# One program block for all stages, with an accumulating store of scaled expert rows

## The diff under test

All stages stand in one block, so no barrier separates them. A routed row carries its weight in one more column (`ROW = D + 2`), and its row number is that of the original row. ScalarE scales each expert row by its weight, and the indirect store adds it into `expert_sum`, zeroed early in the first stage. GpSimd copies row numbers and weights one tile ahead, and a tile's stores wait until those of the tile before have landed. The second expert product uses a 512-wide matmul against high and low parts of W2 side by side and a 256-wide one, with the two halves of PSUM added by VectorE. Padding is written one unit earlier, with larger writes; the loads and bias adds of the residual move from the end into the expert stage, onto GpSimd; the output stage reads the sum and no longer weighs.

```diff
-    yk = nc.dram_tensor("expert_rows", [K2 * S, D], F32).ap()
+    acc = nc.dram_tensor("expert_sum", [S + PADS, D], F32).ap()
...
+        block = keep.enter_context(nc.Block())
...
-            block = ctx.enter_context(nc.Block())
...
+                        if i == 4:
+                            for at, n in ((0, S // P), (S, PADS // P)):
+                                sp.dma_start(acc[at:at + n * P, :].rearrange("(p a) d -> p a d", p=P),
+                                             trow[:, 0, 0, 0:D].unsqueeze(1).to_broadcast([P, n, D])).then_inc(acc_zeroed, 16)
...
-                    elif it == ("place", NH - 1, 0):
+                    elif it == ("place", NH - 2, 0):
+                        sp.wait_ge(pad_ready, 1)
                         sp.wait_ge(counted, 1)
                         for e in range(E):
...
-                            sp.dma_start(xs[bass.ds(r, TS + P), :].rearrange("(p a) d -> p a d", p=P),
-                                         pad[:].unsqueeze(1).to_broadcast([P, TS // P + 1, ROW])).then_inc(padded, 16)
+                            sp.dma_start(xs[bass.ds(r, 2 * TS), :].rearrange("(b p a) d -> p b (a d)", p=P, b=2),
+                                         pad.rearrange("p a d -> p (a d)").unsqueeze(1).to_broadcast(
+                                             [P, 2, 2 * ROW])).then_inc(padded, 16)
...
-                        if u == NH:
+                        if u == NH - 1:
                             pool.wait_ge(padded, 16 * (E + 1))
...
+                sp.wait_ge(pv_done, chunk0[NT])
                 sp.dma_start(b1s[0][:], b1d[0]).then_inc(in_b[0], 16)
                 sp.dma_start(b2s[0][:], rows_bcast(b2[0], P)).then_inc(in_b[0], 16)
+                sp.wait_ge(tables, 1)
+                sp.wait_ge(scattered, 16 * K2 * NT)
+                sp.dma_start(xr[0][:], xs[0:TS, :].rearrange("(a q) d -> q a d", q=P)).then_inc(in_x[0], 16)
...
-                def store(t, p, head):
+                def rows_meta(t, p):
                     pool.wait_ge(in_x[p], 16 * (half(t) + 1))
+                    pool.tensor_copy(wrow[p][:], xr[p][:, :, D + 1])
                     pool.tensor_copy(eidx[p][:], xr[p][:, :, D]).then_inc(idx_done, 1)
+
+                def store(t, p):
+                    if t >= 1:
+                        pool.wait_ge(e_stored, 32 * t)
+                    if t < NTILES - 1:
+                        rows_meta(t + 1, 1 - p)
                     pool.wait_ge(idx_done, t + 1)
-                    pool.wait_ge(e_out, t + 1)
+                    pool.wait_ge(e_scaled, t + 1)
                     for s in range(2):
                         pool.indirect_dma_start(
-                            yk, bass.IndirectOffsetOnAxis(ap=eidx[p][:, s:s + 1], axis=0), esb[p][:, s, :], None,
-                            bounds_check=K2 * S - 1, oob_is_err=False).then_inc(e_stored[p], 16)
+                            acc, bass.IndirectOffsetOnAxis(ap=eidx[p][:, s:s + 1], axis=0), esb[p][:, s, :], None,
+                            bounds_check=S + PADS - 1, compute_op=ALU.add).then_inc(e_stored, 16)
+
+                def residual(t):
...
+                    elif 10 <= t < 10 + NH:
+                        h = t - 10
...
+                        pool.tensor_tensor(xt, xt, bo[:].unsqueeze(1).to_broadcast([P, 2, D]),
+                                           ALU.add).then_inc(xb_done, 1)
...
+                def scale(t, p):
+                    act.wait_ge(idx_done, t + 1)
+                    act.wait_ge(e_out, t + 1)
+                    for s in range(2):
+                        r = nc.scalar.activation(esb[p][:, s, :], esb[p][:, s, :], ACT.Copy, scale=wrow[p][:, s:s + 1])
+                    r.then_inc(e_scaled, 1)
...
-                                last = mm3(pe, ps_e[p][s][:, 0:D], [m[:, h, s * P:(s + 1) * P] for m in midT],
-                                           [w[:, h, :] for w in w2[p]], h == 0, h == HC - 1)
+                                mh, ml = (m[:, h, s * P:(s + 1) * P] for m in midT)
+                                pe.matmul(ps_e[p][s][:], mh, w2[p][:, h].rearrange("q k d -> q (k d)"),
+                                          start=(h == 0), stop=False)
+                                last = pe.matmul(ps_e[p][s][:, 0:D], ml, w2[p][:, h, 0, :], start=False,
+                                                 stop=(h == HC - 1))
...
                     for s in range(2):
                         r = dve.tensor_tensor(esb[p][:, s, :], ps_e[p][s][:, 0:D], b2s[p][:], ALU.add)
+                    r.then_inc(e_half, 1)
+                    dve.wait_ge(e_half, t + 1)
+                    for s in range(2):
+                        r = dve.tensor_tensor(esb[p][:, s, :], ps_e[p][s][:, D:2 * D], esb[p][:, s, :], ALU.add)
                     r.then_inc(e_out, 1)
```

More of the change, by code:

```diff
@@ L165, in build_kernel @@
     NTILES = (K2 * S + E * (TS - 1)) // TS
-    ROW = D + 1
-    NOWHERE = 1.0e6
+    ROW = D + 2
+    PADS = TS
     SCALE = 1.0 / float(D) ** 0.5
@@ L259, in build_kernel @@
             PT = [[sb(f"PT{p}{k}", [P, CH], F32R) for k in "hl"] for p in range(2)]
-            xn = [sb(f"xn{p}", [P, 2, D], F32) for p in range(2)]
+            xn_all = sb("xn", [P, 2, 2, D], F32)
+            xn = [xn_all[:, p] for p in range(2)]
+            pad = xn_all[:].rearrange("p a t d -> p (a t d)")[:, 0:PADS // P * ROW].rearrange("p (a d) -> p a d", d=ROW)
             xres = [sb(f"xres{p}", [P, D], F32) for p in range(2)]
@@ L268, in build_kernel @@
             Wi = [sb(f"Wi{k}", [P, DC, GW], F32R) for k in "hl"]
-            pad = sb("pad", [P, ROW], F32)
+            pad_i = sb("pad_i", [P, PADS // P], I32)
             b1_rows = sb("b1_rows", [P, P], F32)
@@ L359, in build_kernel @@
             padded = sem("padded")
+            acc_zeroed = sem("acc_zeroed")
+            pad_ready = sem("pad_ready")
             b1_in = sem("b1_in")
             b1_stored = sem("b1_stored")
-            block = ctx.enter_context(nc.Block())
             N_W = 6
@@ L435, in _ @@
                 sp.wait_ge(b1_stored, 16)
+                sp.wait_ge(acc_zeroed, 32)
             @block.gpsimd
@@ L460, in _ @@
                                    pattern=[[-1, E], [1, E]], channel_multiplier=0).then_inc(consts, 1)
-                pool.iota(target_i[:], pattern=[[2 * P, NT], [1, K2]], base=0,
-                          channel_multiplier=2).then_inc(consts, 1)
+                pool.iota(target_i[:], pattern=[[P, NT], [0, K2]], base=0,
+                          channel_multiplier=1).then_inc(consts, 1)
+                pool.iota(pad_i[:], pattern=[[1, PADS // P]], base=S, channel_multiplier=PADS // P)
                 pool.iota(base_i[:], pattern=[[REGION, E]], base=0, channel_multiplier=0).then_inc(consts, 1)
@@ L470, in _ @@
                         u = it[1]
+                        if u == NH - 3:
+                            pool.wait_ge(misc_full, job[("xT", NH - 1)] + 1)
+                            link(pool.memset(pad, 0.0))
+                            pool.tensor_copy(pad[:, :, D], pad_i[:]).then_inc(pad_ready, 1)
                         at, tiles = slots_of(u, NT), tiles_of(u)
@@ L476, in _ @@
                         pool.tensor_copy(trow[:, at, :, D], target[:, tiles, :]).then_inc(t_ready, 1)
-                    elif it[0] == "place" and it[2] == 1:
+                    elif it[0] == "place" and it[2] == 2:
                         u = it[1]
@@ L838, in _ @@
                         _, h, s = it
+                        if s == 0 and h == 0:
+                            dve.wait_ge(acc_zeroed, 32)
                         if s == 0 and h >= 1:
@@ L883, in _ @@
                         dve.wait_ge(misc_done, job[it] + 1)
-                        if it[1] == NH - 1:
+                        if it[1] == NH - 2:
                             dve.tensor_copy(pad_row[:], cnt[0:1, :]).then_inc(counted, 1)
@@ L890, in _ @@
                         link(dve, last)
-                    elif kind == "place" and it[2] == 1:
+                    elif kind == "place" and it[2] == 2:
                         at = slots_of(it[1], NT)
@@ L898, in _ @@
                         u = it[1]
-                        at, tiles = slots_of(u, NT), tiles_of(u)
+                        at = slots_of(u, NT)
                         dve.wait_ge(gate_exp, u + 1)
@@ L903, in _ @@
                         link(dve, dve.reciprocal(gr[:, at], gs[:, at]))
-                        dve.tensor_copy(route_w[:, tiles, 0], gr[:, at])
-                        link(dve, dve.tensor_tensor(route_w[:, tiles, 1], gr[:, at], ge[:, at], ALU.mult))
+                        dve.tensor_copy(trow[:, at, 0, D + 1], gr[:, at])
+                        dve.tensor_tensor(trow[:, at, 1, D + 1], gr[:, at], ge[:, at], ALU.mult)
                 rowf, expf, part = (tabf[:, k, :] for k in range(3))
@@ L935, in _ @@
                 dve.wait_ge(tables, 1)
-        XG = 8
-        xall = sbk("xall", [P, NT, D], F32)
+        XG = 4
```

(125 more changed lines are left out.)

27 lines of the change are left out of this document (8 added, 19 removed).

## The computation

```python
x = x + attention(layernorm(x), Qw, Kw, Vw)          # causal, softmax(QK^T / sqrt(256)) V
t = layernorm(x) @ W_in + b_in
topv, topi = top_k(softmax(t @ W_gate + b_gate), 2)
route = scatter(topv / sum(topv), topi)              # two weights per row
mid = relu(einsum('nd,edh->neh', t, W1) + b1)        # 8 experts, 256 -> 1024
eout = einsum('neh,ehd->ned', mid, W2) + b2          # 1024 -> 256
moe = einsum('ne,ned->nd', route, eout)
x = x + (moe @ W_out + b_out)
```

## Where the time went without the edit

| quantity | value |
|---|---|
| median of three runs | 1112.51 us |
| the profiled execution: time, span | 1112.23 us, 1110.4 us |
| TensorE matmul busy | 1055.9 us (95%) |
| VectorE busy | 872.3 us (79%) |
| ScalarE busy | 549.9 us (50%) |
| GpSimd busy | 211.2 us (19%) |
| store into `expert_rows`, issue to landing | 3.0 us (median of 78) |

### One profiled run, no edit

The page is one execution under the profiler, slowest core; times in us unless marked ns, Lnnn a source line. Parts: engine busy times, 40 slices in busy tenths (PEclk is TensorE's granted clock), DMA queues, the critical chain, the costliest instruction groups (busy, mean ns, idle before and its releaser), DMA issues. The chain is left out here.

```text
span 1110.4 us, 22270 instructions
## 1 busy us (share of the span) xinstructions
PE 1055.9 (95%) x7543; PEld 984.9 (89%) x7543; DVE 872.3 (79%) x2261; ACT 549.9 (50%) x1218; POOL 211.2 (19%) x265
## 2 busy tenths in 40 slices
PE   7999999999999999999649999999999999999868
PEld 7888888888888888887549999999999999999858
DVE  6988888877777777676538888888888888888568
ACT  3444444434434444444216656666665665665334
POOL 1001111111111111101201222212222212212270
PEclk9999999999999999999869999999999999999979
DMA  3212111110111101001667676676676676676566
GB/s 94 76 49 67 58 59 58 45 53 24 53 48 39 39 29 44 29 21 39 153 138 248 220 243 223 217 247 223 216 248 225 215 245 226 208 245 233 171 227 228
DMA packets 117344, 153.33 MB, mean 138 GB/s; under 512 B 14941, under 2 KB 99103, under 8 KB 117281
## 3 DMA queue, kind: packets, MB, share of 16 engines
q1 hardware_dynamic: 110464, 135.71, 38.1%
q0 software_dynamic: 6816, 16.83, 4.2%
HBM read 123.85 MB, written 30.49 MB: 139 GB/s over the span
## 5 line engine op out<-in xcount | busy, mean ns | idle before, releaser
L1092 ACT ACTIVATE mid<-ps_h,b1s 128x256 f32<-128x256 f32 x312 | 132.2, 481 | 167.9 <-PE ps_h L41 163.4
L1058 POOL DMA_INDIRECT expert_rows<-esb,eidx x78 | 77.6, 995 | 364.5 <-DVE esb L1207 343.4
L533 ACT ACTIVATE scores<-scores,negm 128x512 f32<-128x512 f32 (+2 forms) x144 | 98.8, 687 | 80.6 <-DVE negm L816 80.6
L1193 DVE CAST midTh<-mid 128x512 fp32r<-128x512 f32 x156 | 72.2, 463 | 54.7 <-ACT mid L1092 54.7
L810 DVE CUSTOM_DVE_ANT_0 scores<-ps_s,causal 128x512 f32<-128x512 f32 (+2 forms) x144 | 92.8, 645 | 27.2 <-PE ps_s L41 17.4
L1195 DVE TENSOR_TENSOR midTl<-mid,midTh 128x512 fp32r<-128x512 f32 x156 | 109.6, 702 | 5.3
L486 POOL DMA_INDIRECT routed_rows<-trow,slot x64 | 62.8, 981 | 237.6 <-DVE slot L896 211.0
L696 PE MATMUL ps_o<-V,PT0h 128*128 128x512 f32 x272 | 102.7, 410 | 2.2 <-DVE PT0l L823 2.2
L696 PE MATMUL ps_o<-V,PT1h 128*128 128x512 f32 x256 | 97.3, 412 | 0.3 <-DVE PT1l L823 0.2
L39 PE MATMUL ps_e<-w20h,midTh 128*128 128x256 f32 x320 | 92.0, 288 | 0.0
L39 PE MATMUL ps_h<-xrTh,w10h 128*128 128x256 f32 x320 | 90.6, 283 | 1.4 <-DVE xrTl L1186 1.4
(11 more groups left out here) (237 smaller groups left out, 3330.7 us busy)
## 6 DMA issues: line engine op xcount, KB each, us to landing
scores<-in_L_ffn_W_dram SPq DMA_DIRECT2D x40, 1024.0 KB, 7.3
w1r<-in_L_ffn_W_dram SPq DMA_DIRECT2D x19, 1024.0 KB, 5.0
w2r<-in_L_ffn_W_dram SPq DMA_DIRECT2D x19, 1024.0 KB, 7.4
xr<-routed_rows SPq DMA_DIRECT2D x39, 257.0 KB, 2.8
yt<-expert_rows SPq DMA_DIRECT2D x16, 512.0 KB, 5.3
b2s<-in_L_ffn_b_dram SPq DMA_DIRECT2D x39, 128.0 KB, 3.1
xn<-in_L_attn_x_dram SPq DMA_DIRECT2D x16, 256.0 KB, 2.9
xres<-in_L_attn_x_dram SPq DMA_DIRECT2D x32, 128.0 KB, 2.6
```

The lines of the kernel that those rows point to most:

```text
L533: nc.scalar.activation(p, p, ACT.Exp, bias=negm[:, i:i + 1], scale=SCALE, accum_out=lsum[:, i, c:c + 1]).then_inc(exp_done, 1)
L1058: pool.indirect_dma_start(yk, bass.IndirectOffsetOnAxis(ap=eidx[p][:, s:s + 1], axis=0), esb[p][:, s, :], None, bounds_check=K2 * S - 1, o ...
L1092: r = nc.scalar.activation(mid[:, h, :], ps_h[q % 2][:, k * TS:(k + 1) * TS], ACT.Relu, bias=b1s[p][:, h:h + 1])
L1193: dve.tensor_copy(midT[0][:, at, :], mid[:, at, :]).then_inc(mid_hi, 1)
```

## Expected

The prediction took TensorE to bound the expert stage. It summed 13 us at the first seam, 3 in the experts and 9 at the end, less 2 for zeroing, to 23 us: from 1112.5 to about 1089 us, between 1079 and 1101.

## Measured

Run time stayed within half a per cent, down by 0.38%.

The kernel after the change took 1107.11 us (median of six runs, 1105.89 to 1108.62), the kernel before 1112.19 us beside it. The ratio is 0.9962, with a 95% interval of 0.9948 to 0.9977: 5 us gained, where 23 were forecast. The profiled span went from 1110.4 to 1104.7 us.

The account below looks back on a forecast made before the run.

Parts of the forecast that it names:

- the bias adds on GpSimd: Expert stage: in sixteen tiles GpSimd's adds may hold VectorE up by some tenths; 3 us gained counted for the stage.
- The accumulating store: Expert tiles: each tile's stores wait for the previous tile's; landing 9 us would mean 1128 us; slower given 0.07.
- The first seam: Between attention and experts: padding one unit earlier and no barrier let the last row store start sooner; 13 us gained.
- Zeroing the sum: Attention stage: zeroing the sum early may cost about 2 us.
- The end: Second seam and output stage: 1 to 2 us saved before the load, about 8 in output; 9 us counted.
- TensorE's part: Expert stage: a wide and a narrow matmul replace three; TensorE gains nearly nothing, at most 6 us over 624 triples.
- the second pair of evictions: Expert tile: VectorE's second pair of adds, another 0.76 us, fits in about 1.5 us of idle time per tile.

## Looking back

### Why the prediction was wrong

The forecast was 1089 us, between 1079 and 1101, by four terms: 13 us gained at the seam between attention and experts, 3 in the expert stage, 9 at the end, 2 lost by zeroing. The kernel took 1107.1 us against 1112.2.

**The step that failed: the bias adds on GpSimd.** The prediction said that "in sixteen tiles GpSimd's bias adds may hold VectorE up by some tenths" and counted 3 us gained for the stage. It lost 15.7 us: the wait was named, but its size was 2.1 us of VectorE's time for each add, not some tenths. This is the main cause of the small gain: the change moved sixteen adds of the output bias into the expert stage, where each falls on VectorE's splits of W2 (four subtractions in each tile, with all operands in SBUF) and holds one of them, so that the four take 4.62 us instead of 2.52. VectorE was idle for only 0.69 us of a tile, so TensorE had to wait for it, and tiles with an add took 13.1 us instead of 11.84. Without the adds the kernel took 1087.3 us, and with the same adds in the same tiles, held back until VectorE reads PSUM, 1086.2 us. So 20 of 1107 us hung on which VectorE operation an add meets. That these two times lie near the forecast is in part luck: the end gave 5 us more than was counted, zeroing took 2.5 us more, and the two cancel in part.

The profile before had the price. In its output stage the same adds ran beside VectorE; its timelines of VectorE and GpSimd there:

```profile
1064.99 5.29 DVE L1343 SCALAR_TENSOR_TENSOR moe<-yt,route_w,part 128x256 f32<-128x256 f32 x4 [4.03 <-ACT part L1291]
1070.20 0.68 DVE L1356 TENSOR_TENSOR moeT0l<-ps_c,moeT0h 128x512 fp32r<-128x512 f32 x1
...
1082.40 0.87 DVE L1343 SCALAR_TENSOR_TENSOR moe<-yt,route_w,part 128x256 f32<-128x256 f32 x2
...
1060.32 22.09 POOL L1280 TENSOR_TENSOR xall<-xall,bo 128x512 f32<-128x512 f32 x16 [8.04 <-POOLq L948]
```

Four weighings with operands in SBUF took 1.3 us each there, while an operation twice as wide that reads PSUM took 0.68. GpSimd's adds went on until 1082.4 us, and from then on the same weighings took 0.47 us each (two in 0.87). The prediction counted on the end losing these adds, and did not carry their price to the place where they went.

The Trainium skill, on its page "SBUF — State Buffer", section "Who interferes with whom", states that a VectorE instruction with two SBUF inputs contends with a GpSimd instruction that reads SBUF, and that one with at most one SBUF input does not, outside the 2-port modes. The runs agree: 4.62 us against 2.52 for the splits, 0.76 us with and without an add for evictions that read PSUM. By the same rule, read before the change, the adds would have had a cost of their own in this stage.

**The accumulating store** was named as the strongest way to a slower kernel, should its landing take 9 us. It landed in 6.1 us (median of 78), and without the adds it cost the tiles nothing: 11.84 us each. It does make the adds dearer. With a plain store and the adds in place the kernel took 1088.9 us: its shorter issue lets about every second add begin beside an operation that reads PSUM, and such a tile takes 11.80 us. With either store the add ends 1.3 us behind the end of the store's issue, and the held split 0.56 us behind the add, so the later end of the issue accounts for the higher price in the traces; no run changed the place alone.

**The first seam** was counted at 13 us, from padding moved one unit ahead and no barrier, with 2 taken off for a delay of the last unit by the padding. It shortened by 15.6 us, and the delay was 3.5 us, so 12 remain: the size was right, the reason only in part. The delay came one unit earlier than forecast: VectorE waited 5.50 instead of 2.03 us at the second-last unit, for the row stores of the unit ahead of it, while at the last unit it waited no longer than before. Moving the padding ahead brought nothing: with the padding alone put back the kernel took 1107.2 us. By the traces three things shortened the seam: the larger padding writes took about 7 us less (18.7 against 25.9, with the padding back in its old place), the missing barrier left 4.0 us from the last row store to the first load of expert rows, against 9.6 before, and from that load to the first split rows it took 4.2 us, against 5.7. No run took one of these back alone.

**Zeroing the sum** was put at 2 us; the attention stage ran about 4.5 us late from then on (read from the traces; no run left the zeroing out). **The end** was put at 9 us and gave 14.0: 2.3 from the last eviction to the load of the sum, and 11.7 in the output stage, which ran at 1.87 us a step from its third step on. Before, steps took 4.1 us while the adds held the weighings, and 1.99 behind them. **TensorE's part** in the expert stage came out about as counted, 3 us: without the adds the stage took 449.4 us from the first eviction to the last, against 453.5 before, 4 us less over 39 tiles, and the second pair of evictions fitted into VectorE's slack.

### What to carry to other kernels

Before work is moved to an engine that is idle, look at what runs beside it in its new place: GpSimd was busy only 19% of the time, and yet sixteen adds of 1.3 us there cost 20 us, because they met operations with all operands in SBUF on a VectorE with 0.69 us to spare in a tile. When such work has to stay, a wait that lines it up with operations that read PSUM may cost nothing, as one line did here. And when several edits go in together, price each at the place where it lands: here the two seams and the end gained 29.6 us, and attention and the experts gave 23.9 back.

### What the runs showed of the hardware that was not expected

- In all 48 whole adds beside the W2 splits (sixteen each in the kernel after, with the padding late, and with the plain store) one split with all operands in SBUF was held, and it ended 0.56 us after the end of the add, whether it had begun up to 0.61 us ahead of the add or 0.36 us into it. So a GpSimd add of 128x512 recorded with 1.30 us lengthened the four splits by up to 1.77 us (4.27 instead of about 2.5 us). An add of half the width lengthened them by 0.9 to 1.5 us.
- An accumulating indirect store of 128 rows kept GpSimd for 1.55 us to issue (median, without the adds), the plain one before the change for 0.98, and the software queue moved 15,520 packets instead of the 8,032 with plain stores, for the same bytes. Its shortest landing was 3.5 us against 2.4, while the medians were alike: 5.0 us without the adds, 5.1 with the plain store.
- Padding writes of 516 KB in runs of two rows landed in 5.0 to 6.1 us (medians of eight writes, in seven runs), those of 385.5 KB in single rows in 9.3.
